# Twelve never-taken branches in TensorE's program, each announced one block ahead

## The chip, the cores and the metric

The kernel runs on one core of a Trainium2 chip. The time is device microseconds of one execution; the time before is 128.73 us, the median of three runs (128.19 to 131.2).

## The reference

Four pre-norm graph layers on 96 nodes of 1024 features in float32; each adds its output to x. The first layer is masked attention between 16 heads with six projections of 1024 x 1024 ahead of it and one behind it.

```python
h = relu(layernorm(x))
q, k, v = h @ wq.T + bq, h @ wk.T + bk, h @ wv.T + bv
q2, k2, v2 = q @ wiq.T + biq, k @ wik.T + bik, v @ wiv.T + biv      # then 16 heads of 64
scores = einsum('hnd,hmd->hnm', q2, k2) / 8 + mask                  # mask from the edges and their types
x = x + einsum('hnm,hmd->hnd', softmax(scores), v2) @ wo.T + bo
h = relu(layernorm(x)); x = x + h @ W_edges.T + bias                # W_edges: 1536 scattered edge weights
h = relu(layernorm(x)); x = x + A2 @ (h @ W.T + b)                  # A2, A3: normalized adjacency
h = relu(layernorm(x)); x = x + A3 @ (relu(A3 @ (h @ W1) + b1) @ W2) + b2
```

## The kernel before

Every weight matrix of 1024 x 1024 is loaded in four chunks of 1 MB into a ring of six buffers, by one DMA queue and in the order of use. The six projections ahead of the attention (q, k, iq, ik, v, iv) use a chunk as it lies: `weights_stay` makes it the stationary operand in pieces of 128 x 64, and 96 columns of activations stream against each piece. A chunk takes 32 `matmul` calls; each float32 call appears in the trace as two pairs of a weight load and a matmul, so a chunk is 64 such pairs, or 128 instructions. These 24 chunks, with the small matmuls for the graph and the scores set in between, fill TensorE's program from about 8 us to 82 us. Behind them come the layers `o` and `W`, which stream split weights in columns of 512 and 256. TensorE's whole program is one straight line without branches.

Of the kernel before, what the change touches and what calls it, by code (L numbers as in the profile page):

```python
# [26 lines left out]
KT = D // P  # L27
# [12 lines left out]
CPL = KT // TPC  # L40
# [15 lines left out]
WARM_UP = 12  # L56
KEEP_BUSY = (5, 4)
ROWS = N + 1


def gnn_kernel(nc, x, weights, bias_t, bias_rows, b1_row, edge_cols, edge_w, edge_rows, type_w, out):
# [6 lines left out]
    with ctx:  # L68
        def sb(name, shape, dt=f32):
            return ctx.enter_context(nc.sbuf_tensor(name, shape, dt))  # L70

        def sem(name):
            return ctx.enter_context(nc.semaphore(name))
# [10 lines left out]
        h_t = sb("h_t", [P, KT, N])  # L84
        q_t = sb("q_t", [P, KT, N])
        k_t = sb("k_t", [P, KT, N])

        xa = sb("xa", [ROWS, D])
        x_hi = sb("x_hi", [ROWS, D], f32r)
        x_lo = sb("x_lo", [ROWS, D], f32r)  # L90
        u = sb("u", [N, D])
# [10 lines left out]
        erow_i = arena[0:2, 1024:1024 + E].bitcast(i32)  # L102
        pick_x = sb("pick_x", [ROWS, N], f32r)
        pick_b = sb("pick_b", [DH + 1, 2, N], f32r)
# [59 lines left out]
        def place(h):  # L164

            return 4 * (2 * (h // 8) + h % 2) + h % 8 // 2
# [10 lines left out]

        PARTS = [(0, MID, MID + HALF), (1, MID + HALF, D), (2, 0, MID)]
        SL = [slice(a, b) for _, a, b in PARTS]

        def part_of(kt):
            return next(i for i, (_, a, b) in enumerate(PARTS) if a <= kt * P < b)

        def part_ps(i):
            bank, a, b = PARTS[i]
            return ps[0:N, bank, 0:b - a]
# [10 lines left out]
        def ev(name):  # L197

            if name not in S:
                S[name] = sem(name)  # L200
            return S[name]
# [4 lines left out]
        def raw_slot(c):  # L206
            return LOADS.index(c) % RAW_RING

        def wait_raw(eng, c):
            eng.wait_ge(raw_in[raw_slot(c)], 16 * (LOADS.index(c) // RAW_RING + 1))  # L210

        def split_index(c):
            return PARTED.index(c)
# [119 lines left out]
        def _(act):  # L333
# [5 lines left out]
            act.dma_start(ew[:], edge_w).then_inc(ev("ew_in"), 16)  # L339
            act.dma_start(xa[N:ROWS, :], bias_rows[0:1, :]).then_inc(ev("rows_in"), 16)  # L340
            act.dma_start(bt[:], bias_t).then_inc(ev("bt_in"), 16)
# [105 lines left out]
        def _(dve):  # L447
# [94 lines left out]
            for c in range(EC):  # L542
# [12 lines left out]
            dve.tensor_tensor(x_lo[:], xa[:], x_hi[:].bitcast(f32), ALU.subtract).then_inc(ev("x_parts"), 1)  # L555
            dve.tensor_tensor(pick_x[:], ident[0:ROWS, 0:N], ident[0:ROWS, N:N + 1].broadcast_to((ROWS, N)),
                              ALU.add).then_inc(ev("x_parts"), 1)
# [119 lines left out]
        def _(pe):  # L677
            def mm(o, l, r, start, stop, shared=False):
                return pe.matmul(o, l, r, start=start, stop=stop, skip_group_check=shared)  # L679

            def wait_split(c, tile):

                pe.wait_ge(lo_done, TPC * split_index(c) + tile + 1)
# [6 lines left out]
                zh, zl = parts_of[z]  # L690
                return [(zh, hi), (zh, lo), (zl, hi)]

            def weights_stay(name, ci, z):

                c = (name, ci)
                wait_raw(pe, c)
                w = raw[:, raw_slot(c), :].rearrange("p (t n) -> p t n", t=TPC)

                def columns_of(ot, t):

                    kt = TPC * ci + t
                    for half in range(2):
                        r = slice(DH * half, DH * half + DH)
                        o = ot * P + DH * half
                        last = mm(ps[r, 2 * y_slot[name] + ot // 4, ot % 4 * N:ot % 4 * N + N], w[:, t, o:o + DH],
                                  z[:, kt, :], kt == 0 and ot % 4 == 0, kt == KT - 1, shared=True)
                    return last

                if ci < CPL - 1:
                    for t in range(TPC):  # L710
                        for ot in range(KT):
                            last = columns_of(ot, t)
                else:
                    for ot in range(KT):
                        for t in range(TPC):
                            last = columns_of(ot, t)
                        if ot == KT // 2 - 1:
                            last.then_inc(ev(f"{name}_low"), 1)
                last.then_inc(whole_used, 1)

            def chunk(c, z, outs):

                pairs = operands(c, z)
                for t in range(TPC):
                    wait_split(c, t)
                    kt = TPC * c[1] + t
                    for pi, (zp, w) in enumerate(pairs):
                        for acc, a, b in outs:
                            last = mm(acc, zp[:, kt, :], w[:, t, a:b], False, False, shared=True)
                last.then_inc(parted_used, 1)  # L730
# [47 lines left out]
            for b in range(3):  # L778
                last = mm(ps[:, 5 + b, :], coef[:], erow[:, b * HALF:(b + 1) * HALF], True, True)
            last.then_inc(ev("cells"), 1)  # L780
            weights_stay("q", 1, h_t)
            pe.wait_ge(ev("h_t"), 2)
            for ci in range(2, CPL):
                weights_stay("q", ci, h_t)
            for ci in range(CPL):
                weights_stay("k", ci, h_t)

            pe.wait_ge(ev("counted"), EC)
            pe.wait_ge(ev("edge_rows"), 4)
# [6 lines left out]
            weights_stay("iq", 0, q_t)  # L796
            pe.wait_ge(ev("present"), 1)
            pe.transpose(ps[0:N, 5, 2 * N:3 * N], cnt[:, 0, :], ident[0:N, 0:N]).then_inc(ev("cnt_tr"), 1)
            for ci in range(1, CPL):
                weights_stay("iq", ci, q_t)  # L800

            pe.wait_ge(ev("k_t"), 2)
            for ci in range(2):
                weights_stay("ik", ci, k_t)
            pe.wait_ge(ev("half_a"), 2)
            for i in range(2):
                pe.transpose(ps[0:N, 7, i * N:(i + 1) * N], half_a[:, i, :], ident[0:N, 0:N]).then_inc(ev("half_tr"), 1)  # L807
            for ci in range(2, CPL):
                weights_stay("ik", ci, k_t)

            pe.wait_ge(ev("iq_t"), 2)
            weights_stay("v", 0, h_t)
# [4 lines left out]
            for pair in range(2):  # L817
                for k in range(4):
                    for odd in range(2):
# [2 lines left out]
                        last = mm(ps[0:N, 4 + 2 * pair + odd, k * N:(k + 1) * N], q2t[r, kt, :], k2t[r, kt, :], True, True)  # L822
                        if k == 3:
                            last.then_inc(ev("scores"), 1)
            for ci in range(1, CPL):
                weights_stay("v", ci, h_t)

            def transpose_probs(banks):
                for b in banks:
                    pe.wait_ge(ev("normalized"), b + 1)  # L830
                    for k in range(4):
                        last = pe.transpose(ps[0:N, 4 + b, k * N:(k + 1) * N], probs[:, 4 * b + k, :], ident[0:N, 0:N])  # L832
                    last.then_inc(ev("probs_tr"), 1)

            def attention(blocks):

                for b in blocks:
                    pe.wait_ge(ev(f"v2_{b}"), 1)
                    for k in range(4):
                        h = 4 * b + k  # L840
                        r = slice(DH * (h % 2), DH * (h % 2) + DH)
                        c0 = (k // 2) * N
                        last = mm(ps[r, 4 + b, c0:c0 + N], v2[:, h * DH:(h + 1) * DH], probs_t[:, place(h), :], True, True)
                    last.then_inc(ev("attn_mm"), 1)

            pe.wait_ge(ev("v_t"), 1)
            pe.wait_ge(ev("a2_sum"), 1)
            for ci in range(2):
                weights_stay("iv", ci, k_t)
            transpose_probs(range(4))  # L850
            pe.wait_ge(ev("v_t"), 2)
            for ci in range(2, CPL):
                weights_stay("iv", ci, k_t)

            def transpose_v2(blocks):
                pe.wait_ge(ev("probs_t"), 4)
                for b in blocks:
                    pe.wait_ge(ev("iv_t"), b // 2 + 1)
                    for k in range(2):
                        last = pe.transpose(v2_ps(b)[:, k * P:(k + 1) * P], q_t[:, 2 * b + k, :], ident[:])  # L860
                    last.then_inc(ev("v2_tr"), 1)
# [8 lines left out]
            def residual_layer(name, z, blocks, part_done):  # L870

                outs = [(part_ps(i), a, b) for i, (_, a, b) in enumerate(PARTS)]
                for ci in range(CPL - 2):
                    pe.wait_ge(blocks, ci + 1)
                    chunk((name, ci), z, outs)
                pe.wait_ge(blocks, CPL)
                last_chunks([(name, 2), (name, 3)], z, outs, part_done)
# [6 lines left out]
            into_parts(pick_x[:], x_lo, (2,))  # L884
            transpose_v2(range(2, 4))
            attention(range(4))
            residual_layer("o", "attn", ev("attn_l"), ev("o_part"))

            def edge_weights(chunks):
# [4 lines left out]
                                  c == 0 and i == 0, c == EC - 1 and i == 2)  # L894
                return last

            pe.wait_ge(ev("b_lo"), 1)
            pe.wait_ge(ev("stats1"), 1)
            into_parts(pick_b[:, 0, :], b_parts, (0,)).then_inc(ev("l1b_mm"), 1)
# [93 lines left out]
```

## Time and profile before

| what | before |
|---|---|
| time, median of 3 runs | 128.73 us (128.19 to 131.2) |
| profiled execution: its own time | 129.75 us |
| profiled execution: span | 128.0 us |
| TensorE matmuls, busy | 120.5 us (94%), 2029 instructions |
| TensorE weight loads, busy | 110.4 us (86%), 2029 instructions |
| VectorE busy | 71.7 us (56%) |
| ScalarE busy | 47.1 us (37%) |
| HBM read | 36.15 MB |
| chain that ended last | TensorE 88%, VectorE 5%, DMA 3%, issue 2% |

The profile is of one execution; the busy time of an engine leaves out its branch, register and semaphore instructions. The chain of waits is followed back from the last instruction to whatever released each step; "issue" in it, and in the column of releasers, is time in which an engine waited for nothing that the profile shows. PE is TensorE's matmul, PEld its weight load, which overlaps the matmuls. The granted TensorE clock is 1.00 in every stretch of the trace.

### The profile page before, as it was taken

What the parts mean: (1) busy time and instruction counts of PE and PEld (TensorE: products, weight loads), DVE (VectorE), ACT (ScalarE), POOL (GpSimd) and SP (SyncE); (2) the same over time, 40 slices, a digit from 0 to 9 for tenths busy, and PEclk for the clock granted to TensorE, in tenths of its full rate; (3) what the DMA queues carried; (4) which work ended last, traced back from release to release, by engine and by line L of the source; (5) the groups of instructions that cost most, each with busy time, mean ns of one, the idle gap of its engine ahead of it and who ended that gap; (6) DMA issues with size and microseconds to landing.
All of it is one profiled execution on the core that took longest, in us unless ns stands there. A gap on an engine that the chain in (4) does not pass through costs nothing.

```text
span 128.0 us, 4503 instructions
## 1 busy us (share of the span) xinstructions
PE 120.5 (94%) x2029; PEld 110.4 (86%) x2029; DVE 71.7 (56%) x145; ACT 47.1 (37%) x90; POOL 24.7 (19%) x55
## 2 busy tenths in 40 slices
PE   3989999989999999999999999999999899999990
PEld 3977999989899998988899989988798788688970
DVE  2678999803230431033924019769937799957741
ACT  4176800000052000000890069779942598007110
POOL 5038799700481000000072000000000000000000
PEclk9999999999999999999999999999999999999999
DMA  4999999999999999999769998899990000000004
GB/s 120 389 416 411 419 412 410 407 410 398 407 417 410 412 425 404 422 369 369 292 233 364 402 348 317 335 394 435 387 404 38 0 5 0 0 0 0 5 0 123
DMA packets 5853, 36.83 MB, mean 288 GB/s; under 512 B 1181, under 2 KB 1278, under 8 KB 1482
## 3 DMA queue, kind: packets, MB, share of 16 engines
q1 hardware_dynamic: 5138, 36.38, 71.5%
q8 instruction: 16, 0.26, 0.8%
q10 hardware_dynamic: 696, 0.17, 0.6%
q14 instruction: 3, 0.02, 0.0%
HBM read 36.15 MB, written 0.39 MB: 285 GB/s over the span
## 4 chain that ended last, share of the span: by engine, by line
PE 88%; DVE 5%; DMA 3%; issue 2%; ACT 1%; DVEq 0%
PE ps L679 86%; DMA xa<-x 3%; DVE stats L486 2%; PE ps L832 1%; DVE u L652 1%; PE ps L860 1%; DVE mv L490 1%; DVE a_s L656 0%; DVE xa L673 0%; DVE rstd L494 0%; PE ps L807 0%; DVE u L518 0%; DVE a_s L517 0%; ACT set_a_hi L359 0%; ACT w96t L424 0%
## 5 line engine op out<-in xcount | busy, mean ns | idle before, releaser
L679 PE MATMUL ps<-h_t,raw 128*64 128x96 f32 x768 | 33.5, 247 | 0.7 <-issue 0.6
L679 PEld LDWEIGHTS ps<-h_t,raw 128*64 128x64 f32 x768 | 32.3, 137 | 2.0 <-issue 1.7
L462 DVE TENSOR_TENSOR w_lo<-raw,w_hi 128x2048 fp32r<-128x2048 f32 x10 | 22.4, 2284 | 6.6 <-ACT w_hi L352 6.6
L679 PE MATMUL ps<-k_t,raw 128*64 128x96 f32 x512 | 22.8, 247 | 0.3 <-issue 0.3
L679 PEld LDWEIGHTS ps<-k_t,raw 128*64 128x64 f32 x512 | 21.7, 137 | 1.1 <-issue 0.8
L352 ACT ACTIVATE w_hi<-raw 128x2048 fp32r<-128x2048 f32 x10 | 18.7, 1909 | 7.7 <-DMA raw<-weights 7.7
L400 ACT ACTIVATE arena<-arena,nmx 96x96 f32<-96x96 f32 x16 | 5.7, 361 | 22.2 <-DVE nmx L606 22.2
L679 PE MATMUL ps<-q_t,raw 128*64 128x96 f32 x256 | 11.3, 247 | 0.1
L679 PEld LDWEIGHTS ps<-q_t,raw 128*64 128x64 f32 x256 | 10.8, 137 | 0.4 <-issue 0.2
L679 PE MATMUL ps<-ident 128*128 128x128 f32 x42 | 6.9, 330 | 2.1 <-POOL digit L270 2.1
L679 PE MATMUL ps<-w_hi,set_b_hi 128*96 128x256 f32 (+1 forms) x32 | 8.7, 314 | 0.0
L679 PE MATMUL ps<-w_hi,set_b_lo 128*96 128x256 f32 (+1 forms) x32 | 8.6, 308 | 0.0
L679 PE MATMUL ps<-w_lo,set_b_hi 128*96 128x256 f32 (+1 forms) x32 | 8.6, 308 | 0.0
L679 PEld LDWEIGHTS ps<-ident 128*128 128x128 f32 x42 | 6.4, 241 | 2.5 <-POOL digit L270 2.1
L679 PE MATMUL ps<-w_hi,set_a_hi 128*96 128x256 f32 (+1 forms) x30 | 8.3, 322 | 0.2 <-ACT set_a_hi L359 0.2
L327 POOL TENSOR_TENSOR arena<-arena,rs 96x384 f32<-96x384 f32 x4 | 3.2, 824 | 26.0 <-DVE rs L611 26.0
L473 DVE TENSOR_TENSOR arena<-ps,bt 128x384 f32<-128x384 f32 x4 | 2.2, 557 | 10.7 <-PE ps L679 10.7
L679 PE MATMUL ps<-w_lo,set_a_hi 128*96 128x256 f32 (+1 forms) x30 | 8.1, 318 | 0.0
L390 ACT ACTIVATE dsq<-deg 96x2 f32<-96x2 f32 x1 | 0.2, 205 | 21.0 <-DVE deg L577 21.0
L679 PE MATMUL ps<-w_hi,set_a_lo 128*96 128x256 f32 (+1 forms) x30 | 7.7, 318 | 0.0
L486 DVE BATCH_NORM_STATS2 stats<-ps 96x6 f32<-96x256 f32 (+1 forms) x9 | 4.6, 515 | 4.6 <-PE ps L679 4.5
L366 ACT ACTIVATE std<-mv,eps_t 96x1 f32<-96x1 f32 x4 | 1.2, 294 | 14.9 <-DVE mv L490 14.9
(148 smaller groups left out, 159.1 us busy)
## 6 DMA issues: line engine op xcount, KB each, us to landing
raw<-weights SPq DMA_DIRECT2D x34, 1024.0 KB, 7.4
xa<-x SPq DMA_DIRECT2D x1, 384.0 KB, 3.5
out<-xa SPq DMA_DIRECT2D x1, 288.0 KB, 2.6
out<-xa ACTq DMA_DIRECT2D x1, 96.0 KB, 2.1
xa<-bias_rows SPq DMA_DIRECT2D x2, 16.0 KB
bt<-bias_t ACTq DMA_DIRECT2D x1, 24.0 KB, 12.8
ecol_i<-edge_cols ACTq DMA_DIRECT2D x1, 18.0 KB, 3.5
arena<-edge_rows ACTq DMA_DIRECT2D x1, 12.0 KB
```

The source lines that it names most:

```text
L327: pool.tensor_tensor(probs[:, 4 * b:4 * b + 4, :], probs[:, 4 * b:4 * b + 4, :], rs[:, 4 * b:4 * b + 4].unsqueeze(2).broadcast_to((N, 4, N ...
L352: act.activation(w_hi[:, i % SPLIT_RING, s], raw[:, raw_slot(c), s], ACT.Copy)\
L366: act.activation(std[:, i:i + 1], mv[:, i, 1:2], ACT.Sqrt, bias=eps_t[0:N, :]).then_inc(ev(f"std{i}"), 1)
L400: last = act.activation(probs[:, h, :], probs[:, h, :], ACT.Exp, bias=nmx[:, h:h + 1], scale=-1.0, accum_out=sm[:, h:h + 1])
L462: dve.tensor_tensor(w_lo[:, i % SPLIT_RING, s], raw[:, raw_slot(c), s], w_hi[:, i % SPLIT_RING, s].bitcast(f32), ALU.subtract)\
L473: dve.tensor_tensor(dst[:, 4 * b:4 * b + 4, :], yt_ps(y_slot[name], b), bt[:, bias_of[name], 4 * b:4 * b + 4].unsqueeze(2).broadcast_to((P ...
L486: return dve.bn_stats(stats[:, i, seg, :], xt)
L490: dve.bn_aggr(mv[:, i, :], stats[:, i, 0:nseg, :]).then_inc(ev(f"mv{i}"), 1)
L652: dve.tensor_scalar(u[:, SL[part]], part_ps(part), mv[:, i, 0:1], 0.0, ALU.subtract, ALU.max)\
L679: return pe.matmul(o, l, r, start=start, stop=stop, skip_group_check=shared)
L832: last = pe.transpose(ps[0:N, 4 + b, k * N:(k + 1) * N], probs[:, 4 * b + k, :], ident[0:N, 0:N])
L860: last = pe.transpose(v2_ps(b)[:, k * P:(k + 1) * P], q_t[:, 2 * b + k, :], ident[:])
```

## The change

A register `never` of TensorE holds 0. `cut(n)` ends the present instruction block with a branch "if never < 0, go to part n + 2, else to part n" and begins part n right behind it; the condition is never true. `announce` marks a place in the program, and the branch of the next cut is tied to it as its hint. The first mark stands ahead of chunk ("q", 1), each later one right behind the branch of the cut before. Parts 12 and 13, targets of the last two branches, begin with a plain branch to the next instruction. Twelve cuts stand in the stretch of the six projections, some of them inside a chunk; loops over chunks are written out for that, and the order of matmuls stays the same.

```diff
--- before.py
+++ after.py
@@ -56,6 +56,7 @@
 WARM_UP = 12
 KEEP_BUSY = (5, 4)
 ROWS = N + 1
+CUTS = 12
 
 
 def gnn_kernel(nc, x, weights, bias_t, bias_rows, b1_row, edge_cols, edge_w, edge_rows, type_w, out):
@@ -678,6 +679,26 @@
             def mm(o, l, r, start, stop, shared=False):
                 return pe.matmul(o, l, r, start=start, stop=stop, skip_group_check=shared)
 
+            never = pe.alloc_register("never")
+            pe.reg_mov(never, 0)
+            hints = []
+
+            def announce():
+
+                hints.append(pe.mark_branch_hint_location())
+
+            def cut(n):
+
+                pe.br_lt(never, 0, on_true=f"pe_part{n + 2}", on_false=f"pe_part{n}").branch_hint(hints[n])
+                nc.switch_bb(f"pe_part{n}", parent=nc.cur_bb.parent)
+                if n + 1 < CUTS:
+                    announce()
+
+            def part(n):
+
+                pe.br(f"pe_part{n}")
+                nc.switch_bb(f"pe_part{n}", parent=nc.cur_bb.parent)
+
             def wait_split(c, tile):
 
                 pe.wait_ge(lo_done, TPC * split_index(c) + tile + 1)
@@ -690,7 +711,7 @@
                 zh, zl = parts_of[z]
                 return [(zh, hi), (zh, lo), (zl, hi)]
 
-            def weights_stay(name, ci, z):
+            def weights_stay(name, ci, z, between=None):
 
                 c = (name, ci)
                 wait_raw(pe, c)
@@ -708,10 +729,14 @@
 
                 if ci < CPL - 1:
                     for t in range(TPC):
+                        if t and between:
+                            between()
                         for ot in range(KT):
                             last = columns_of(ot, t)
                 else:
                     for ot in range(KT):
+                        if ot == KT // 2 and between:
+                            between()
                         for t in range(TPC):
                             last = columns_of(ot, t)
                         if ot == KT // 2 - 1:
@@ -778,12 +803,17 @@
             for b in range(3):
                 last = mm(ps[:, 5 + b, :], coef[:], erow[:, b * HALF:(b + 1) * HALF], True, True)
             last.then_inc(ev("cells"), 1)
+            announce()
             weights_stay("q", 1, h_t)
             pe.wait_ge(ev("h_t"), 2)
-            for ci in range(2, CPL):
-                weights_stay("q", ci, h_t)
-            for ci in range(CPL):
+            cut(0)
+            weights_stay("q", 2, h_t)
+            weights_stay("q", 3, h_t)
+            for ci in (0, 2):
+                cut(1 + ci // 2)
                 weights_stay("k", ci, h_t)
+                weights_stay("k", ci + 1, h_t)
+            cut(3)
 
             pe.wait_ge(ev("counted"), EC)
             pe.wait_ge(ev("edge_rows"), 4)
@@ -796,17 +826,18 @@
             weights_stay("iq", 0, q_t)
             pe.wait_ge(ev("present"), 1)
             pe.transpose(ps[0:N, 5, 2 * N:3 * N], cnt[:, 0, :], ident[0:N, 0:N]).then_inc(ev("cnt_tr"), 1)
-            for ci in range(1, CPL):
-                weights_stay("iq", ci, q_t)
+            weights_stay("iq", 1, q_t, lambda: cut(4))
+            weights_stay("iq", 2, q_t)
+            weights_stay("iq", 3, q_t, lambda: cut(5))
 
             pe.wait_ge(ev("k_t"), 2)
-            for ci in range(2):
-                weights_stay("ik", ci, k_t)
+            weights_stay("ik", 0, k_t)
+            weights_stay("ik", 1, k_t, lambda: cut(6))
             pe.wait_ge(ev("half_a"), 2)
             for i in range(2):
                 pe.transpose(ps[0:N, 7, i * N:(i + 1) * N], half_a[:, i, :], ident[0:N, 0:N]).then_inc(ev("half_tr"), 1)
-            for ci in range(2, CPL):
-                weights_stay("ik", ci, k_t)
+            weights_stay("ik", 2, k_t)
+            weights_stay("ik", 3, k_t, lambda: cut(7))
 
             pe.wait_ge(ev("iq_t"), 2)
             weights_stay("v", 0, h_t)
@@ -822,8 +853,11 @@
                         last = mm(ps[0:N, 4 + 2 * pair + odd, k * N:(k + 1) * N], q2t[r, kt, :], k2t[r, kt, :], True, True)
                         if k == 3:
                             last.then_inc(ev("scores"), 1)
-            for ci in range(1, CPL):
-                weights_stay("v", ci, h_t)
+            cut(8)
+            weights_stay("v", 1, h_t)
+            weights_stay("v", 2, h_t)
+            cut(9)
+            weights_stay("v", 3, h_t)
 
             def transpose_probs(banks):
                 for b in banks:
@@ -845,12 +879,14 @@
 
             pe.wait_ge(ev("v_t"), 1)
             pe.wait_ge(ev("a2_sum"), 1)
-            for ci in range(2):
-                weights_stay("iv", ci, k_t)
+            weights_stay("iv", 0, k_t)
+            cut(10)
+            weights_stay("iv", 1, k_t)
             transpose_probs(range(4))
             pe.wait_ge(ev("v_t"), 2)
-            for ci in range(2, CPL):
-                weights_stay("iv", ci, k_t)
+            weights_stay("iv", 2, k_t)
+            cut(11)
+            weights_stay("iv", 3, k_t)
 
             def transpose_v2(blocks):
                 pe.wait_ge(ev("probs_t"), 4)
@@ -884,6 +920,7 @@
             into_parts(pick_x[:], x_lo, (2,))
             transpose_v2(range(2, 4))
             attention(range(4))
+            part(12)
             residual_layer("o", "attn", ev("attn_l"), ev("o_part"))
 
             def edge_weights(chunks):
@@ -894,6 +931,7 @@
                                   c == 0 and i == 0, c == EC - 1 and i == 2)
                 return last
 
+            part(13)
             pe.wait_ge(ev("b_lo"), 1)
             pe.wait_ge(ev("stats1"), 1)
             into_parts(pick_b[:, 0, :], b_parts, (0,)).then_inc(ev("l1b_mm"), 1)
```

## Rows read from the trace of the kernel before

**Rows 1.** Chain of waits, around 60 us: start us, us, what.
```profile
56.48 0.25 issue
56.73 6.16 PE ps L679 x128
62.90 0.13 issue
```

**Rows 2.** Timeline of TensorE's weight loads: start us, us, what, idle before.
```profile
56.73 2.01 PEld L679 LDWEIGHTS ps<-h_t,raw 128*64 128x64 f32 x46 [0.44 <-issue]
...
63.03 6.05 PEld L679 LDWEIGHTS ps<-h_t,raw 128*64 128x64 f32 x145 [0.32 <-issue]
...
76.22 5.31 PEld L679 LDWEIGHTS ps<-k_t,raw 128*64 128x64 f32 x128
```

**Rows 3.** DMA queues; then idle of line 679's weight loads by releaser: us, times.
```profile
q8 instruction: 16, 0.26, 0.8%
...
  issue: 3.8, 12
```

## Prediction

> TensorE bounds the kernel where the change acts: between about 8 and 84 us it streams 24 one-megabyte weight chunks as stationary operands, and the chain of waits runs through it with no other engine, interrupted only by "issue" pieces of 0.25 and 0.13 us [rows 1]. Without interruption, 128 weight loads take 5.31 us, so 41.5 ns for a load and its matmul [rows 2]. The interruptions, 0.44 us and 0.32 us ahead of a weight load in the same rows, come roughly once per 128 such pairs, which is 256 instructions. The profile has 16 instruction packets with 0.26 MB together, 16 KB each [rows 3]; so I read each interruption as TensorE waiting for its next block of instructions, fetched while the weight stream fills the DMA queues.
>
> [...]
## The result and the profile after

With the change the kernel takes 134.28 us (median of four runs, 133.05 to 135.6) beside 128.57 us for the kernel before (median of four, 128.19 to 131.2). By the medians it is slower by 5.7 us; ratios here and below leave out executions in a slower state of the chip, and so taken the kernel needs 1.0377 times the time, 95% interval 1.0296 to 1.0459, which is nearly 5 us. The profiled execution took 134.61 us, its span is 132.9 us, and the mean granted TensorE clock is 0.974; it was 1.0 before.

The chain of waits of the changed kernel, where [rows 1] had small pieces of "issue", has one large one (start us, us, what):

```profile
9.44 13.00 PE ps L680 x291
22.45 3.94 issue
26.38 16.17 PE ps L680 x300
...
42.77 13.35 PE ps L680 x320
...
56.43 23.26 PE ps L680 x546
```

From 26.4 us to the end of the projections no other "issue" piece is left. The timeline of the weight loads shows the same beside [rows 2] (start us, us, engine, line, what, idle before it):

```profile
12.98 9.27 PEld L680 LDWEIGHTS ps<-h_t,raw 128*64 128x64 f32 x224 [0.42 <-issue]
26.38 12.07 PEld L680 LDWEIGHTS ps<-h_t,raw 128*64 128x64 f32 x224 [4.13 <-issue]
...
50.60 5.34 PEld L680 LDWEIGHTS ps<-k_t,raw 128*64 128x64 f32 x128
...
66.27 7.95 PEld L680 LDWEIGHTS ps<-h_t,raw 128*64 128x64 f32 x192
```

Two things are to be seen. One idle time of 4.13 us stands in the middle of the first chunk of `k`, between two weight loads of the same form. And the 224 loads behind it take 12.07 us, while 224 loads at the 41.5 ns of [rows 2] take 9.3 us. Windows over the two stretches say why (window, its length, busy us of each engine, granted clock, DMA share, GB/s):

```profile
22.45:26.38 3.93, 0.00 (x0) 0.00 (x0) 3.52 (x4) 0.00 (x0) 3.33 (x3) 0.87 1.01 402
...
25.50:32.00 6.50, 5.62 (x70) 5.62 (x72) 0.47 (x1) 0.00 (x0) 0.35 (x1) 0.50 0.81 320
32.00:33.00 1.00, 1.00 (x26) 1.00 (x24) 0.00 (x0) 0.00 (x0) 0.00 (x0) 0.90 0.97 393
```

TensorE does nothing for 3.9 us; in the last of these microseconds its granted clock falls from 1.00 to 0.50, and it comes back only after 32 us. The three runs with a mean clock of 0.974 took 133.95 to 135.6 us, the one with 0.987 took 133.05 us.

The page of the profile and the idle time of line 680's weight loads by releaser, which answer to [rows 3]:

```profile
q8 instruction: 16, 0.26, 0.8%
...
  issue: 5.8, 7
```

There were 12 gaps with 3.8 us before. Now there are 7 with 5.8 us, 4.13 us of them in one. The number of instruction packets is unchanged, 16: nothing more is fetched than before.

The account: the first chunk of `o` starts at 89.96 us instead of 85.11 us, 4.85 us later, and what follows takes as long as before. The first load of `q` was already 0.95 us late (9.44 instead of 8.49 us), because the warm-up matmuls ran slower in this execution (their 24 weight loads take 5.20 us here, 4.25 us in the kernel before); the other kernels below begin `q` between 8.5 and 8.9 us, so that part is not put down to the change. The other 3.9 us are the idle (4.1 us) and the halved clock behind it (12.07 - 9.3 = 2.8 us), less about 3 us for the small gaps that are gone.

What a small gap costs can be read from the stretch from the first load behind the chunks of `k` to the first load of `o`. In the kernel before, with six of the seven gaps of the projections:

```profile
31.30 0.99 PEld L679 LDWEIGHTS ps<-dst_oh,arena 128*96 128x96 bf16 x12
...
85.11 0.47 PEld L679 LDWEIGHTS ps<-w_hi,set_b_hi 128*96 128x96 f32 x3
```

and in the changed kernel, with none:

```profile
38.57 0.99 PEld L680 LDWEIGHTS ps<-dst_oh,arena 128*96 128x96 bf16 x12
...
89.96 0.48 PEld L680 LDWEIGHTS ps<-w_hi,set_b_hi 128*96 128x96 f32 x3
```

That is 53.81 us beside 51.39 us, 2.42 us more, while the six gaps have 1.81 us of idle: each costs 0.10 us beyond its idle. This is the prediction's load that overlaps nothing: the page of the kernel before has 137 ns for one load,

```profile
L679 PEld LDWEIGHTS ps<-h_t,raw 128*64 128x64 f32 x768 | 32.3, 137 | 2.0 <-issue 1.7
```

and uninterrupted the next load starts after 41.5 ns in the mean, within those 137. At a gap the trace shows none that does, and the idle is counted from the end of the 137 ns, so that 137 - 41.5 = 95.5 ns come on top.

### The profile page after: what moved, and what is told of

Its sections match the earlier page's. It is cut to its first block, busy times and chain, and to the rows that moved or that the text cites. A ratio compares the mean times of both kernels' runs of the same rounds, so it can differ in the third digit from the quotient of the medians.

```text
span 132.9 us, 4527 instructions
## 1 busy us (share of the span) xinstructions
PE 122.9 (92%) x2029; PEld 113.8 (86%) x2029; DVE 71.7 (54%) x145; ACT 47.2 (36%) x90; POOL 24.7 (19%) x55
## 4 chain that ended last, share of the span: by engine, by line
PE 90%; issue 4%; DVE 3%; POOL 1%; ACT 1%; POOLq 0%; DVEq 0%
PE ps L680 88%; PE ps L866 1%; DVE u L653 1%; PE ps L896 1%; DVE stats L487 1%; DVE a_s L657 0%; DVE mv L491 0%; DVE xa L674 0%; PE ps L838 0%; POOL ident L266 0%; ACT set_a_hi L360 0%; ACT w96t L425 0%; POOL later L268 0%; PE ps L828 0%; ACT u1t L427 0%
## 5 line engine op out<-in xcount | busy, mean ns | idle before, releaser
L680 PE MATMUL ps<-h_t,raw 128*64 128x96 f32 x768 | 35.5, 258 | 3.9 <-issue 3.9
L680 PEld LDWEIGHTS ps<-h_t,raw 128*64 128x64 f32 x768 | 34.7, 146 | 4.8 <-issue 4.5
L463 DVE TENSOR_TENSOR w_lo<-raw,w_hi 128x2048 fp32r<-128x2048 f32 x10 | 22.4, 2286 | 5.3 <-ACT w_hi L353 5.3
L680 PE MATMUL ps<-k_t,raw 128*64 128x96 f32 x512 | 21.9, 246 | 0.0
L680 PE MATMUL ps<-ident 128*128 128x128 f32 x42 | 8.0, 365 | 2.1 <-POOL digit L271 2.1
L680 PEld LDWEIGHTS ps<-ident 128*128 128x128 f32 x42 | 7.4, 272 | 2.5 <-POOL digit L271 2.1
L474 DVE TENSOR_TENSOR k_t<-ps,bt 128x384 f32<-128x384 f32 x4 | 2.2, 558 | 13.1 <-PE ps L680 13.1
```

The lines of the kernel that those rows point to most:

```text
L463: dve.tensor_tensor(w_lo[:, i % SPLIT_RING, s], raw[:, raw_slot(c), s], w_hi[:, i % SPLIT_RING, s].bitcast(f32), ALU.subtract)\
L474: dve.tensor_tensor(dst[:, 4 * b:4 * b + 4, :], yt_ps(y_slot[name], b), bt[:, bias_of[name], 4 * b:4 * b + 4].unsqueeze(2).broadcast_to((P ...
```

## Experiments

The reading to be tested, called the order theory in the expectations: TensorE's instructions come in blocks of 256, one fetch after another. An instruction packet is one DMA transfer of 16 KB on the instruction queue (16 with 0.26 MB together on q8). In the trace of the kernel before, the seven gaps inside the projections stand ahead of TensorE's instructions number 962, 1218, 1729, 1985, 2242, 2497 and 3010, one or two times 256 apart to within one, and each ends 1.3 to 1.5 us after an instruction packet did. The long idle of the changed kernel stands ahead of instruction 705, at such a block boundary (the next is the one that was at 962). By the theory the announcements make the fetcher bring the block two on from the running one first; the block that TensorE needs next comes only after it.

The rivals: that branches with announcements themselves cost time; that a target two parts on is harmful in any order; that only the start of the program is the trouble.

### The target one part on

The target is counted from the branch.

```diff
-                pe.br_lt(never, 0, on_true=f"pe_part{n + 2}", on_false=f"pe_part{n}").branch_hint(hints[n])
+                pe.br_lt(never, 0, on_true=f"pe_part{n + 1}", on_false=f"pe_part{n}").branch_hint(hints[n])
```

> Same twelve branches and announcements at the same places; only the announced target is one part on, which is the block that comes next after the one being fetched anyway. Order theory (in the changed kernel the block two on was fetched ahead of the block that was needed first, and TensorE stood 4.1 us for it): no idle time over 1 us at the float32 matmuls between 10 and 85 us, granted clock 1.00 throughout, the 0.2 to 0.5 us gaps of the kernel before mostly gone, 125 to 127 us. Rival, that a branch with an announcement itself costs time: still one idle of about 4 us near 22 us, 133 to 135 us.

Measured: 130.49 us beside 129.65 us for the kernel before on the same chip, ratio 1.0060 (1.0021 to 1.0098). The long idle is gone and the granted clock is 1.00, with all twelve branches and announcements in place. But the kernel is not faster than before; the interval has it 0.2 to 1.0% slower. The timeline of its weight loads shows fewer gaps, and larger ones:

```profile
12.29 18.68 PEld L680 LDWEIGHTS ps<-h_t,raw 128*64 128x64 f32 x448 [0.42 <-issue]
...
33.35 2.01 PEld L680 LDWEIGHTS ps<-q_t,raw 128*64 128x64 f32 x47 [0.38 <-issue]
...
45.48 4.81 PEld L680 LDWEIGHTS ps<-k_t,raw 128*64 128x64 f32 x114 [1.18 <-issue]
...
57.30 2.34 PEld L680 LDWEIGHTS ps<-h_t,raw 128*64 128x64 f32 x55 [0.87 <-issue]
```

The times of the instruction packets suggest a reason: they start at 24.4, 31.0, 36.3 and 43.0 us, 5.3 to 6.7 us apart, while a block runs in about 5.3 us (128 pairs in 5.31 us). If the fetches follow one another at the pace of the blocks or slower, an earlier request can't help. This is argued and not tested by itself: an announcement of the block that comes next anyway may also be without any effect. This half of the expectation (125 to 127 us) was wrong.

### The branches without announcements

```diff
-                pe.br_lt(never, 0, on_true=f"pe_part{n + 2}", on_false=f"pe_part{n}").branch_hint(hints[n])
+                pe.br_lt(never, 0, on_true=f"pe_part{n + 2}", on_false=f"pe_part{n}")
```

> The twelve branches stay, none is announced. Order theory: without announcements nothing is fetched out of order, so no idle near 22 us, granted clock 1.00, and the gaps of 0.2 to 0.5 us once per 256 instructions are back: 128 to 129.5 us, as before the change. Rival, that the branches cost the time (each stops the instruction stream): 133 to 135 us, with idle time at them.

The marks go with the hints. Measured: 130.3 us beside 129.65 us for the kernel before on the same chip, ratio 1.0026 (0.9917 to 1.0135). The granted clock is 0.999, and no idle stands at a branch in its trace or in that of the changed kernel. The twelve branches are not the cost of nearly 5 us; the interval is too wide to tell 0.6 us from nothing.

The gaps came back, but not at 0.2 to 0.5 us as expected: the trace, of one of the longer executions (131.7 us), has three, of 1.49, 1.06 and 1.35 us at 28.46, 46.48 and 58.91 us, again ahead of block boundaries. So gaps of about 1 us, as in the run with the target one part on, occur without any announcement.

### The first mark at the start of the program

```diff
+            announce()
             pe.wait_ge(consts, 5)
             keep_busy(WARM_UP)
...
             last.then_inc(ev("cells"), 1)
-            announce()
```

> The changed kernel with one line moved: the first announcement stands at the start of TensorE's program, ahead of the warm-up matmuls, all others and all targets as in the changed kernel. Order theory: the block that TensorE stood for at 22.4 us is fetched in the first microseconds, so the later announcements skip nothing: no idle over 1 us, granted clock 1.00, 125 to 127 us although all targets are two parts on. Rival, that a target two parts on is harmful wherever its block stands in the order: the idle of about 4 us and the halved clock stay, 133 to 135 us.

Measured: 133.85 us, ratio 1.0287 (1.0200 to 1.0374). The idle did not vanish as expected; it moved one block ahead, as the chain of waits shows:

```profile
6.95 9.34 PE ps L680 x196
16.28 4.71 issue
20.99 21.10 PE ps L680 x404
```

It now stands ahead of instruction 449, 256 earlier than in the changed kernel. The announcement was executed at 0.95 us, but the first instruction packet still comes at 12.6 us (12.8 us in the kernel before). So a fetch announced this early wasn't begun early; the reading that fits is that it is only first in line when fetching begins, and the block in front of it has to wait. The expectation was wrong on when a fetch can start, and the time came out as its rival had it (133 to 135 us, with the idle and a mean clock of 0.972). Against that rival, a target two parts on that is harmful in any order, stands the trace: the other eleven announcements have such targets too, and up to the end of the projections no further idle of over 0.2 us stands behind this one. And the same target, announced at another place, makes TensorE stand for another block.

### The last six announcements alone

```diff
-                pe.br_lt(never, 0, on_true=f"pe_part{n + 2}", on_false=f"pe_part{n}").branch_hint(hints[n])
+                branch = pe.br_lt(never, 0, on_true=f"pe_part{n + 2}", on_false=f"pe_part{n}")
+                if n >= 6:
+                    branch.branch_hint(hints[n - 6])
...
-                if n + 1 < CUTS:
+                if 6 <= n + 1 < CUTS:
                     announce()
...
-            announce()
             weights_stay("q", 1, h_t)
```

> Of the twelve announcements the first six are left out (their branches stay), the last six are as in the changed kernel. Order theory: the first announcement that jumps over a block makes TensorE stand, wherever it is: nothing long near 22 us, the gaps of 0.2 to 0.5 us as before the change until about 48 us, then one idle of 4 to 6 us between 54 and 59 us with a lower granted clock behind it, 132 to 137 us. Rival, that only the start of the program is the trouble (fetches slow while the first weight chunks come in): no idle over 1 us anywhere, 126 to 128 us.

Measured in one execution, so without an interval: 136.53 us, beside a median of 129.65 us for the kernel before on the same chip; granted clock 0.975. The timeline of the weight loads has the small gaps first, then the large one:

```profile
33.41 1.87 PEld L680 LDWEIGHTS ps<-q_t,raw 128*64 128x64 f32 x44 [0.36 <-issue]
...
44.60 4.65 PEld L680 LDWEIGHTS ps<-k_t,raw 128*64 128x64 f32 x111 [0.29 <-issue]
56.44 7.06 PEld L680 LDWEIGHTS ps<-k_t,raw 128*64 128x64 f32 x113 [6.09 <-issue]
```

The idle of 6.09 us is at 56.4 us, where the order theory had put it, and far from the start of the program; so the start of the program is not what makes the trouble. Behind it the clock is low again, 0.68 in the mean of 56.4 to 64 us (window, length, busy us, granted clock, DMA share, GB/s):

```profile
56.40:64.00 7.60, 7.56 (x127) 7.56 (x128) 0.75 (x2) 0.00 (x0) 0.00 (x0) 0.68 0.26 88
```

### Without the first announcement, and without the second

```diff
-                pe.br_lt(never, 0, on_true=f"pe_part{n + 2}", on_false=f"pe_part{n}").branch_hint(hints[n])
+                branch = pe.br_lt(never, 0, on_true=f"pe_part{n + 2}", on_false=f"pe_part{n}")
+                if n != 0:
+                    branch.branch_hint(hints[n])
```

The mark of the first goes with it; the other kernel has `n != 1` and leaves out the mark of the second.

> The changed kernel without its first announcement; the first branch stays, the other eleven announcements and all targets as they were. Order theory: the first one is never fetched for, since the second replaces it while the ordinary fetch of the block before is still under way; it is the second that jumps over a block. So nothing changes: one idle of 3.5 to 4.5 us near 22 us, halved clock behind it, 133 to 135.5 us. Rival, that the first announcement (for the very block that TensorE stands for) starts the trouble: no such idle, 125 to 128 us, or the idle elsewhere.

> The changed kernel without its second announcement; the second branch stays, the first and the other ten announcements as they were. Order theory: now the first one gets its fetch in time, and the third jumps over the block after it: no idle near 22 us, one idle of 3.5 to 6 us one block (256 instructions) later, between 27 and 33 us, halved clock behind it, 133 to 136 us. Rival, that the second announcement alone is at fault: no idle over 1 us, 125 to 127 us.

Measured in one execution each, so without an interval: 133.13 us without the first and 134.11 us without the second, beside 130.36 us for the kernel before. The timeline of the weight loads without the first:

```profile
26.45 10.55 PEld L680 LDWEIGHTS ps<-h_t,raw 128*64 128x64 f32 x223 [4.71 <-issue]
```

and without the second:

```profile
12.20 14.55 PEld L680 LDWEIGHTS ps<-h_t,raw 128*64 128x64 f32 x352 [0.42 <-issue]
32.17 5.79 PEld L680 LDWEIGHTS ps<-h_t,raw 128*64 128x64 f32 x96 [5.41 <-issue]
```

Without the first announcement the idle stays at the same block. Without the second, the loads run through the old place (352 in one piece, 224 in the changed kernel), and the idle of 5.41 us stands 128 loads, one block, later. The granted clock is 0.50 from 25.8 to 29 us without the first and from 29.1 to 35.8 us without the second. Both came out as the order theory had it: the idle follows the first announcement that gets its fetch ahead of a block still missing. That the second announcement replaces the first while a fetch is under way was the author's assumption; no trace shows it.

The long idle times, and one gap of the kernel before, end nearly the same distance behind an instruction packet (read from the DMA records of each trace, us):

```
kernel                packet         TensorE resumes   after   ahead of instruction
before                24.84-25.79    27.26             1.47    962
changed               23.88-24.97    26.38             1.41    705
first mark early      18.46-19.56    20.99             1.43    449
last six alone        54.04-55.11    56.44             1.33    1986
without the first     23.95-25.05    26.45             1.40    706
without the second    29.71-30.71    32.17             1.46    962
```

In the changed kernel an earlier packet had come at 18.93 to 20.03 us, in time for 22.45 us, and TensorE did not go on with it. In the kernel before, the packet of the same rank came at 18.70 to 19.78 us, and there is no gap at that boundary. That the earlier packet held the block two on is inferred, from this and from the unchanged number of packets; no record names a packet's content.

## Why the prediction was wrong

The prediction was 125.9 us, 2.8 us faster; measured were 134.28 us, and the change made the kernel 3.0 to 4.6% slower (95% interval). The main cause: an announcement had the block two on from the running one fetched before the next block, so TensorE stood idle for 4.1 us at one block boundary, and its clock, halved from the last microsecond of the idle time on (granted 0.50 from 25.5 to 32 us), cost another 2.8 us. That it was the announced block that came first is inferred from where the idle stands in each run; no record names a packet's content. With the announced target moved from two parts on to one, and nothing else changed, the idle and the low clock are gone and the kernel takes 1.0060 (1.0021 to 1.0098) times the time of before. With only the last six announcements kept, the idle moves to where these begin and is 6.1 us long. With the second announcement left out, it stands one block later, at instruction 962 instead of 705.

- That the small gaps of TensorE are waits for its next 256 instructions was right. They stand 256 or 512 instructions apart, to within one, and each ends 1.3 to 1.5 us after an instruction packet, a transfer of 16 KB. The trace has 16 such packets, 0.26 MB in all. The runs with announcements speak against fetches in the program's order alone: such an order gives no reason why the idle moves from instruction 705 to 962 with the second announcement left out, and to 449 with the first one moved to the program's start.
- That all 12 gaps with 3.8 us were such waits was wrong in size. Seven are inside the projections, with 2.3 us, or about 3 us with the 0.10 us that each costs beyond its idle. The rest (0.42 us at the first `q` chunk after the graph's small matmuls, for one) are there in the changed kernel as well.
- The step that failed is that an announcement lets a fetch start earlier ("so that fetches can start earlier"). In no trace do two instruction packets overlap (each takes 0.9 to 1.9 us, and the next starts 3.3 us or more behind its start), and in the changed kernel the packet that ended the idle came 4.95 us after the one before it, although TensorE stood from 22.4 us; a block runs in about 5.3 us. (Packets can be closer: at 60.7 us in the kernel before two start 3.7 us apart.) An announcement didn't add a fetch beside the others; it changed the order. Where only the target was moved to the next part, the packets came 5.3 to 6.7 us apart between 24 and 43 us, gaps of 1.18 and 0.87 us remained, and the time was not better than before. In place of the forecast gain stood the idle of 4.1 us and the low clock's 2.8 us, for which the sum had no term.
- The gaps did vanish in the changed kernel, but only behind the long idle. That the gain from them, about 3 us, lies near the 3.4 us forecast is luck: all seven of a smaller total went, where three quarters of a larger one had been expected. That the idle is what gave the fetches their lead was not tested by itself.
- The branches were put at 0.6 us. Alone, without announcements, they gave a ratio of 1.0026 (0.9917 to 1.0135), and no idle stands at one; 0.6 us is neither shown nor excluded.
- The prediction's rival came near the mechanism: an announced block displaces the next one, which is then no longer there. But the packets stayed at 16, so nothing points to a block that was lost and fetched again; it came late. The rival was priced as twelve waits of 0.5 us, and that its 134.7 us lies so near the measured time is luck: it was one wait of 4.1 us, and the clock behind it, which no term of the sum held, cost nearly as much as the seven gaps together.

## What to carry to other kernels

Before an announcement is aimed further ahead, look at what the fetcher would be doing in that time: here one fetch followed the other about as fast as the blocks run (with the target one part on, packets 5.3 to 6.7 us apart between 24 and 43 us, and a block in about 5.3 us), and TensorE stood 4.1 us once a block two on was announced. The gaps of about 0.3 us were cheap beside that, seven of them about 3 us in all, where the one idle with the low clock behind it cost 4.1 + 2.8 us; price the low clock as a term of its own (2.8 us here, 1.3 us without the first announcement). And the branches can be run without their announcements: twelve never-taken ones changed the time by between -0.8 and 1.4%, which sets them apart from what the announcements cost.

## What was not expected of the hardware

- One idle of 3.9 us on TensorE was followed by a granted clock of 0.50 from 25.5 to 32 us, though the engine was busy again from 26.4 us. The low stretch isn't always that long: without the first announcement the idle was 4.71 us, the clock was 0.50 from 25.8 to 29 us and 1.00 from 29.2 us, and the 223 loads behind it took 10.55 us, 1.3 us instead of 2.8 us more than at the full clock.
- As the moves of the idle have it, the announced block was fetched ahead of one that comes earlier in the program and was not yet there. With the first announcement moved to the program's start the idle stood one block earlier, with the second left out one block later (instruction 449, 705 or 962).
- An announcement executed at 0.95 us did not lead to an instruction packet before 12.6 us.
- TensorE went on 1.2 to 1.5 us after a packet ended, in every gap at a block boundary: 1.34 to 1.48 us in the seven of the kernel before, 1.29 to 1.52 us in those with the target one part on and without announcements, 1.24 us at 33.41 us with the last six announcements alone.
